# Head and tail of a pipelined GNN kernel rearranged: first transpose, first aggregation, layer-norm shift, last z

**Profiler page.** One profiled execution on the slowest core, in us unless ns is written; L12 is line 12 of the kernel. 1 busy time (PEld: TensorE's weight loads), 2 busy tenths in 40 slices (PEclk: granted clock), 3 DMA queues, 4 the chain that ended last, 5 costly groups with the idle time before them and its releaser, 6 DMA issues.

```text
span 437.6 us, 8225 instructions
## 1 busy us (share of the span) xinstructions
PE 428.1 (98%) x2528; PEld 214.2 (49%) x2528; DVE 344.5 (79%) x738; ACT 344.1 (79%) x621; POOL 334.7 (76%) x309
## 2 busy tenths in 40 slices
PE   8999999999999999999999999999999999999995
PEld 3445444454545555555555454545554545454542
DVE  6888896887978788787887878788797878776665
ACT  6877986888778887788878887788877888776764
POOL 2686699868797887887788787986879778786554
PEclk9999999999999999999999999999999999999999
DMA  8578543694428844387525864268542874345331
GB/s 258 109 170 205 108 115 93 165 221 112 117 73 193 215 98 120 82 213 185 115 76 134 220 149 104 89 167 215 120 120 72 190 208 81 99 96 109 85 74 72
DMA packets 120693, 59.59 MB, mean 136 GB/s; under 512 B 103520, under 2 KB 104544, under 8 KB 120672
## 3 DMA queue, kind: packets, MB, share of 16 engines
q1 hardware_dynamic: 119952, 58.48, 54.7%
q10 hardware_dynamic: 720, 0.86, 0.6%
HBM read 25.76 MB, written 8.39 MB: 78 GB/s over the span
## 4 chain that ended last, share of the span: by engine, by line
PE 87%; DVE 4%; POOL 3%; ACT 2%; DMA 2%; issue 1%; SPq 0%; DVEq 0%; POOLq 0%
PE agg_ps L332 9%; PE n_ps L316 9%; PE r_ps L316 9%; PE r_ps L318 9%; PE r_ps L317 9%; PE z_ps L318 8%; PE z_ps L317 8%; PE z_ps L316 8%; PE n_ps L318 8%; PE n_ps L317 8%; DMA w_raw<-in_packed 1%; POOL p_buf L869 1%; DMA hT<-nat 1%; DVE aggT L653 1%; DVE n_ps L703 1%
## 5 line engine op out<-in xcount | busy, mean ns | idle before, releaser
L869 POOL TENSOR_TENSOR p_buf<-z_buf,h 128x512 f32<-128x512 f32 x96 | 121.3, 1263 | 10.2 <-ACT z_buf L490 9.2
L850 POOL TENSOR_TENSOR hT<-h,hT 128x512 f16<-128x512 f32 x64 | 74.1, 1158 | 62.5 <-ACT hT L501 62.5
L691 DVE SCALAR_TENSOR_TENSOR n_ps<-z_buf,n_ps 128x512 f32<-128x512 f32 x95 | 66.0, 695 | 49.8 <-ACT n_ps L495 49.1
L495 ACT ACTIVATE n_ps<-n_ps,w_raw 128x512 f32<-128x512 f32 x95 | 62.9, 662 | 34.2 <-PE n_ps L318 34.2
L485 ACT ACTIVATE r_buf<-r_ps,bias_rz 128x512 f32<-128x512 f32 x96 | 66.0, 687 | 22.8 <-PE r_ps L318 19.5
L698 DVE TENSOR_TENSOR h<-p_buf,n_ps 128x512 f32<-128x512 f32 x94 | 64.6, 687 | 18.0 <-POOL p_buf L869 15.9
L653 DVE TENSOR_TENSOR aggT<-agg_ps,aggT 128x512 f16<-128x512 f32 x96 | 65.9, 686 | 15.2 <-ACT aggT L481 13.6
L703 DVE SCALAR_TENSOR_TENSOR n_ps<-n_ps,bias_hn,r_buf 128x512 f32<-128x512 f32 x95 | 71.6, 753 | 0.8 <-ACT r_buf L485 0.8
L490 ACT ACTIVATE z_buf<-z_ps,bias_rz 128x512 f32<-128x512 f32 x95 | 65.0, 684 | 1.5
L481 ACT ACTIVATE aggT<-agg_ps 128x512 f16<-128x512 f32 x96 | 56.3, 586 | 8.3 <-PE agg_ps L332 7.6
L332 PEld LDWEIGHTS agg_ps<-adj,nat 128*128 128x128 f16 x768 | 50.9, 98 | 22.7 <-DVE adj L640 0.2
(11 more groups left out here) (103 smaller groups left out, 821.8 us busy)
## 6 DMA issues: line engine op xcount, KB each, us to landing
adj_raw<-in_adj SPq DMA_DIRECT2D x32, 256.0 KB, 3.1
x_out<-in_x_t SPq DMA_DIRECT2D x32, 256.0 KB, 2.9
out<-x_out SPq DMA_DIRECT2D x31, 256.0 KB, 2.2
x_nat<-in_x SPq DMA_DIRECT2D x29, 256.0 KB, 2.9
nat<-hT SPq DMA_TRANSPOSE x64, 3.1
hT<-nat SPq DMA_TRANSPOSE x32, 3.2
x_nat<-in_x ACTq DMA_DIRECT2D x2, 128.0 KB, 2.9
x_nat<-in_x SPq DMA_DIRECT2D x2, 128.0 KB, 2.6
```

The source lines that it names most:

```text
L691: nc.vector.scalar_tensor_tensor(n_ps[:, p, :], z_buf[:, p, :], 1.0, n_ps[:, p, :], ALU.subtract, ALU.mult).then_inc(q_ready, 1)
L850: nc.gpsimd.tensor_tensor(hT[:, l + 1, j, 1, :], h32[:, l + 1, j, :], hT[:, l + 1, j, 0, :], ALU.subtract).then_inc(lo_ready, 1)
L869: made = nc.gpsimd.tensor_tensor(p_buf[:, p, cols], z_buf[:, p, cols], h32[:, l, j, cols], ALU.mult)
```

**Timings so far.**

| what | value |
|---|---|
| measured time, median of 3 runs | 439.59 us (439.14 to 441.25) |
| the profiled execution: its own time, and its span | 439.43 us, 437.6 us |
| PE busy | 428.1 us (98% of the span) |
| DVE busy | 344.5 us (79%) |
| ACT busy | 344.1 us (79%) |
| POOL busy | 334.7 us (76%) |
| chain that ended last, share of PE | 87% |
| granted TensorE clock | 1.00 over the profiled span |

**Task.**

```python
A = (adj != 0).astype(x.dtype)
h = jnp.maximum(_layernorm(x, axis=-1), 0.0)
for i in range(3):
    m = jnp.einsum('bnd,de->bne', h, weight[i])
    aggr = jnp.einsum('bst,bsd->btd', A, m)
    gi = aggr @ w_ih.T + b_ih
    gh = h @ w_hh.T + b_hh
    i_r, i_z, i_n = jnp.split(gi, 3, axis=-1)
    h_r, h_z, h_n = jnp.split(gh, 3, axis=-1)
    r = jax.nn.sigmoid(i_r + h_r)
    z = jax.nn.sigmoid(i_z + h_z)
    n = jnp.tanh(i_n + r * h_n)
    h = (1.0 - z) * n + z * h
x = x + h
```

**Change tried.**

- SP issues the transpose of tile 0's normed state ahead of the loads of x tile 3 and of adjacency tiles 2 and 3, and places the first loads of the next batch ahead of and behind the transpose of tile 1.
- PE runs the first aggregation between fold 0 and folds 1 and 2, and the second group of four warm-up matmuls is gone. ACT and DVE likewise take the first aggregate's high part and rest ahead of tile 1's.
- The layer norm's shift (minus mean times inverse deviation) was one VectorE instruction that waited for GpSimd. Now VectorE negates the mean right after the moments, and GpSimd multiplies it by the inverse deviation, for all 32 tiles.
- In the first steps the cast of adjacency tile 2 goes from GpSimd to VectorE and that of tile 3 the other way, and `agg_lo`, `first_lo`, `wgi_hi` and `split_wgi` change places.
- In the last step z is computed in two halves of 256 columns in two PSUM banks. Both halves of its `last_reset` now come ahead of the last-but-one state's subtraction. GpSimd adds x to the second half of z*h, where VectorE did this in two dependent operations.

The core of the diff (the renamed semaphores and the removed `SHIFT_AT` table are cut):

```diff
--- before.py
+++ after.py
@@ -41,7 +40,7 @@
 POOL_CAST_AT = (None, None, 12, 13)
 
 SECOND = {
-    STATS_AT: (2, 4, 5, 7), MOMENTS_AT: (3, 5, 6, 8), SHIFT_AT: (4, 6, 7, 9),
+    STATS_AT: (2, 4, 5, 7), MOMENTS_AT: (3, 5, 6, 8),
     NORM_AT[0]: (4, 6, 7, 9), NORM_AT[1]: (5, 7, 8, 10), NORM_AT[3]: (6, 8, 9, 11),
...
@@ -192,6 +191,10 @@
         def folded(l):
             return (fold_ps, z_ps, normed_ps[:, 0, :])[l][:, 0:GATES * P]
 
+        def half_z(part):
+
+            return (z_ps if part == 0 else fold_ps)[:, half(part)]
+
         def steps_to(b, t):
             return b * STEPS + (t + 1)
...
@@ -289,14 +296,19 @@
             load_adj(0, 0)
             sp.dma_start(w_raw[:, W_NEXT_AT:PACKED], packed[:, W_NEXT_AT:PACKED]).then_inc(next_loaded, 16)
             load_adj(0, 1)
+
+            sp.wait_ge(head_lo, parts_to(0))
+            turn_into_hT(0)
             load_x(0, 3)
             load_adj(0, 2)
             load_adj(0, 3)
-            for j in range(TILES):
+            load_x(1, 0)
+            sp.wait_ge(head_lo, parts_to(1))
+            turn_into_hT(1)
+            load_x(1, 1)
+            for j in range(2, TILES):
                 sp.wait_ge(head_lo, parts_to(j))
                 turn_into_hT(j)
-                if j < 2:
-                    load_x(1, j)
             for t in range(FIRST):
                 slot(HEAD, 0, t)
             with sp.Fori(0, batches - 3) as b:
@@ -348,7 +360,7 @@
                 wait(pe, h_ready, steps_to(b, t - 2))
                 if kind == HEAD and t == 1:
 
-                    pe.wait_ge(adj_ready[TILES - 1], 1)
+                    pe.wait_ge(adj_ready[2], 1)
                 if final(kind, t):
                     for part in range(2):
                         product(half_n(part), whh, hT[:, l, j, :, half(part)], 2)
@@ -366,10 +378,15 @@
                         product(n_ps[:, t % 2, :], whh, hT[:, l, j], 2).then_inc(head_hidden, 1)
                         pe.wait_ge(fold_copied, 1)
                     wait(pe, z_ready, steps_to(b, t - 1))
-                    product(z_ps[:, :], whh, hT[:, l, j], 1, last=False)
+                    if final(kind, t):
+                        for part in range(2):
+                            product(half_z(part), whh, hT[:, l, j, :, half(part)], 1, last=False)
+                            product(half_z(part), wgi[:, l], agg[:, :, half(part)], 1, first=False).then_inc(z_made, 1)
+                    else:
+                        product(z_ps[:, :], whh, hT[:, l, j], 1, last=False)
                 if live(kind, t + 1):
                     aggregate(kind, b, t + 1)
-                if live(kind, t):
+                if live(kind, t) and not final(kind, t):
                     product(z_ps[:, :], wgi[:, l], agg, 1, first=False).then_inc(z_made, 1)
                 if live(kind, t + 1) and not late:
                     hidden_r(b, t + 1)
@@ -402,11 +419,10 @@
             pe.wait_ge(wih_loaded, 16)
             fold(0)
             keep_warm(WARM_FOLDED)
+            aggregate(HEAD, 0, 0)
             pe.wait_ge(next_loaded, 16)
             fold(1)
             fold(2)
-            keep_warm(WARM_FOLDED)
-            aggregate(HEAD, 0, 0)
             pe.wait_ge(wlo_ready, 1)
             hidden_r(0, 0)
             pe.wait_ge(wlo_ready, 2)
@@ -435,7 +451,7 @@
 
             def norm(kind, b, j, q):
                 if q == 0:
-                    act.wait_ge(shift_ready, made_to(b, j))
+                    act.wait_ge(shift_ready, shifts_to(b, j))
 
                     if kind == HEAD and b == 1 and j < 2:
                         act.wait_ge(head_lo, parts_to(TILES - 2 + j))
...
@@ -502,9 +518,9 @@
 
             def last_z_and_n(b, t):
 
-                act.wait_ge(z_made, steps_to(b, t))
-                for target, part in ((z_buf[:, t % 2, half(0)], 0), (z_ps[:, half(1)], 1)):
-                    nc.scalar.activation(target, z_ps[:, half(part)], ACT.Sigmoid,
+                for target, part in ((z_buf[:, t % 2, half(0)], 0), (half_z(1), 1)):
+                    act.wait_ge(z_made, steps_to(b, t) + part)
+                    nc.scalar.activation(target, half_z(part), ACT.Sigmoid,
                                          bias=bias_rz[:, 1:2], scale=1 / WSCALE).then_inc(z_ready, 1)
                 for target, part in ((half_n(0), 0), (r_buf[:, (t - 1) % 2, half(1)], 1)):
                     act.wait_ge(n_made, steps_to(b, t) + part)
@@ -560,20 +576,21 @@
             whh_hi()
             for q in range(QUAD):
                 head_norm(1, q)
+            agg_hi(0, 0)
             head_first_hi(1)
-            agg_hi(0, 0)
             wgi_hi(0)
             copy_folded(1)
             copy_folded(2)
             act.wait_ge(fold_copied, 2)
             head_norm(2, 0)
+            head_norm(2, 1)
             act.wait_ge(bias_ready, 2)
             r_sigmoid(0, 0)
-            for q in range(1, QUAD):
-                head_norm(2, q)
+            head_norm(2, 2)
+            head_norm(2, 3)
+            head_first_hi(2)
             agg_hi(0, 1)
             z_sigmoid(0, 0)
-            head_first_hi(2)
             tanh(0, 0)
             head_norm(3, 0)
             head_norm(3, 1)
@@ -585,11 +602,12 @@
             z_sigmoid(0, 1)
             tanh(0, 1)
             state_hi(0, 0)
+            wgi_hi(1)
             slot(HEAD, 0, 2)
-            wgi_hi(1)
-            for t in range(TILES - 1, TILES + 2):
+            slot(HEAD, 0, 3)
+            wgi_hi(2)
+            for t in range(TILES, TILES + 2):
                 slot(HEAD, 0, t)
-            wgi_hi(2)
             for t in range(TILES + 2, FIRST):
                 slot(HEAD, 0, t)
             with act.Fori(0, batches - 3) as b:
@@ -613,20 +631,13 @@
                 if part == 1:
                     last.then_inc(stats_made, 1)
 
-            def moments(j):
+            def moments(b, j):
 
                 for q in range(QUAD):
                     last = nc.vector.bn_aggr(mean_var[:, j, q, :], stats[:, j % 2, q, :])
                 last.then_inc(moments_ready, 1)
-
-            def shifted(b, j):
-
-                dve.wait_ge(rstd_ready, tiles_to(b, j))
-                return nc.vector.scalar_tensor_tensor(shift[:, j, :], mean_var[:, j, :, 0], -1.0, rstd[:, j, :],
-                                                      ALU.mult, ALU.mult)
-
-            def negated(b, j):
-                shifted(b, j).then_inc(shift_ready, 1)
+                dve.wait_ge(moments_ready, tiles_to(b, j))
+                nc.vector.tensor_scalar(shift[:, j, :], mean_var[:, j, :, 0], -1.0, None, ALU.mult).then_inc(mean_negated, 1)
 
             def first_lo(b, j):
                 dve.wait_ge(first_hi_ready, made_to(b, j))
@@ -664,24 +675,22 @@
                 p = t % 2
                 first, second = half(0), half(1)
                 dve.wait_ge(z_ready, steps_to(b, t) + 1)
-                nc.vector.tensor_tensor(p_buf[:, p, second], z_ps[:, second], h32[:, l, j, second],
+                nc.vector.tensor_tensor(p_buf[:, p, second], half_z(1), h32[:, l, j, second],
                                         ALU.mult).then_inc(halves_made, 1)
                 dve.wait_ge(n_ready, steps_to(b, t))
                 nc.vector.scalar_tensor_tensor(half_n(0), z_buf[:, p, first], 1.0, half_n(0),
                                                ALU.subtract, ALU.mult).then_inc(q_ready, 1)
                 dve.wait_ge(n_ready, steps_to(b, t) + 1)
-                nc.vector.scalar_tensor_tensor(half_n(1), z_ps[:, second], 1.0, r_buf[:, 1 - p, second],
+                nc.vector.scalar_tensor_tensor(half_n(1), half_z(1), 1.0, r_buf[:, 1 - p, second],
                                                ALU.subtract, ALU.mult).then_inc(q_ready, 1)
                 dve.wait_ge(q_ready, steps_to(b, t))
                 dve.wait_ge(p_ready, steps_to(b, t))
                 nc.vector.tensor_tensor(x_out[:, j, first], p_buf[:, p, first], half_n(0),
                                         ALU.subtract).then_inc(h_ready, 1)
                 dve.wait_ge(q_ready, steps_to(b, t) + 1)
-                dve.wait_ge(xt_loaded[j], loads_to(b + t // STEPS))
-                nc.vector.tensor_tensor(half_n(1), x_out[:, j, second], half_n(1), ALU.subtract).then_inc(w_made, 1)
-                dve.wait_ge(w_made, 1)
-                dve.wait_ge(halves_made, 1)
-                nc.vector.tensor_tensor(x_out[:, j, second], p_buf[:, p, second], half_n(1), ALU.add).then_inc(h_ready, 1)
+                dve.wait_ge(p_ready, steps_to(b, t) + 1)
+                nc.vector.tensor_tensor(x_out[:, j, second], p_buf[:, p, second], half_n(1),
+                                        ALU.subtract).then_inc(h_ready, 1)
 
             def new_state(kind, b, t):
 
@@ -691,7 +700,8 @@
                 nc.vector.scalar_tensor_tensor(n_ps[:, p, :], z_buf[:, p, :], 1.0, n_ps[:, p, :],
                                                ALU.subtract, ALU.mult).then_inc(q_ready, 1)
```

(66 more changed lines are left out.)

**Predicted.** The prediction took the kernel as bound by TensorE almost everywhere, busy for 98% of the span. Gains of 1.2 + 0.4 us in the head and 0.8 us in the tail summed to 2.4 us, giving 437.2 us, range 436.0 to 439.3 us.

**After the run.** Run time went up by 0.61%.

The changed kernel takes 442.37 us (median of 10 runs, 441.99 to 444.03); the kernel before takes 439.66 us beside it (median of 10). The ratio is 1.0061, with a 95% interval from 1.0044 to 1.0077.

The account below looks back on a forecast made before the run.

Parts of the forecast that it names:

- the step that failed: Steady part: moving the layer norm's shift from VectorE to GpSimd, 76% busy, should be worth nothing, as TensorE bounds it.
- The 1.2 us: Head: aggregation ahead of folds 1 and 2 readies the first aggregate product by about 12.3, not 13.52, taking out 1.2 us.
- The 0.4 us: TensorE's remaining waits, 1.5 us for n products and 0.4 for a later transpose: regrouped orders give back about 0.4 us.
- forecast 0.8 us: Last step: second tanh about 0.6 us earlier, a dependent 0.42 us VectorE operation gone, GpSimd limiting the end; 0.8 us in all.
- The feared way to a slower kernel: Head: x tile 3 lands late, adjacency tile 1 is cast over 2 us later, TensorE stalls before the second aggregation; 440.0 us.

**Why the prediction was wrong.**

**The main cause: moving the layer norm's shift from VectorE to GpSimd cost about 5 us.** The shift is minus the mean times the inverse deviation, 128x4 elements for a tile. Before, one VectorE instruction made it. Now VectorE negates the mean one step earlier, ahead of the aggregate's rest, and GpSimd multiplies. With that move undone in the changed kernel from the second batch on, it takes 437.28 us in place of 442.37; with the move alone made in the kernel before, again from the second batch on, that takes 444.99 us in place of 439.35. The prediction put the move at nothing, because TensorE bounds the steady part and GpSimd was 76% busy. This is the step that failed. A share of busy time over the whole run said nothing of the one stretch in each batch where GpSimd runs gapless and TensorE soon waits for what comes behind. The move brings two waits to each batch of the steady part:

- GpSimd's product of 128x4 elements takes 0.20 us and pushes all behind it by 0.33 us. A cast of the adjacency (1.94 us) and two state operations (1.27 us each) follow without a gap, then the new state, then the reset of n, for which TensorE waits: one step in twelve takes 4.76 us where it took 4.46. With the product left out (the shift is then unscaled) that step takes 4.42 us and the kernel 440.24 us.
- VectorE's negation, also of 128x4 elements, takes up to 1.05 us instead of 0.17, as it waits until a running GpSimd operation ends, and it stands ahead of the aggregate's rest, which TensorE needs next: another step takes 4.79 us where it took 4.33. With the negation computed from PSUM, in the same place, it takes 0.16 us, the step 4.33 us, and the kernel 439.88 us.

That wait could have been seen in the trace of the kernel before. There the old shift, just as small, took 603 ns on average, with 152 ns as the shortest and 1200 ns as the longest, against 155 ns for the moments of the same tile. In the steady batches this cost TensorE nothing, because it stood behind the aggregate's rest, where VectorE had time until the next tanh. The prediction took a tiny operation as free wherever it stands.

The old place was not free everywhere, and here the move gained. In the first steps ScalarE waited for the old shift (for 0.59 us at 51.08 us). Steps 10 and 12 take 4.81 and 4.60 us in the kernel before and 4.77 and 4.60 with the old shift in the changed kernel, but 4.33 us each in every kernel with the moved one. That makes about 0.7 us; that the waits of ScalarE are what stretched these two steps is inferred, not tested.

**The head: forecast 1.2 + 0.4 us, found about 1.** The 1.2 us was for the first aggregation ahead of folds 1 and 2, so that the first product on the aggregate starts at 12.3 us. That step was right: it starts at 12.41 us, where it started at 13.52. The 0.4 us was what the regrouped orders should take out of TensorE's later waits, for two resets of n (1.5 us) and a transpose (0.4 us). This term was mis-sized. In the changed kernel the shorter wait for a reset is gone, but the longer one went from 1.03 to 1.29 us, and the later wait for a transpose from 0.37 to 0.58. With the old shift put back TensorE's lead at step 14 was 0.9 us, so on balance the regrouped orders gave nothing. The changed kernel's 1.3 us, and the 1.8 us of the two kernels whose negation does not wait (behind the rest, or from PSUM), hold the gain of the moved shift at steps 10 and 12.

**The tail: forecast 0.8 us, found 0.7.** The forecast was that the second tanh of the last step moves up by 0.6 us and that one dependent VectorE operation goes. From the start of the last aggregation the second tanh started after 6.69 us and now after 6.09, the last subtraction after 8.32 and now after 7.49, and the span ended after 10.9 us and now after 10.2, as also with the old shift put back.

**The feared way to a slower kernel did not come.** It was that x tile 3, loaded behind the transpose, would land late and hold up the cast of adjacency tile 1. The cast started at 13.77 us (14.65 before) and the second aggregation at 14.51 (15.47 before).

So the gains of head and tail are real, and with the old shift they stand alone: 437.28 us, 2.1 us (0.5%) under the kernel before. That this lies so near the forecast of 437.2 us is partly luck: in the profiled executions head and tail give 0.9 and 0.7 us, the span going from 437.6 to 435.9 us, where the forecast had 1.6 and 0.8. In the whole change they were outweighed by two waits of 0.3 and 0.46 us that come back in each batch.

**What to carry to other kernels.**

In a pipelined kernel a loss of 0.8 us in each turn soon outweighs a one-time gain in head and tail (here six turns against some 2 us), so look first at what a change does to the loop, even to its smallest instructions. Engine slack is no licence to move work there: find the stretch where that engine runs gapless and see who waits behind it. When the same small operation shows a mean several times its minimum, it waits for something; find out for what before putting it ahead of work on the critical path.

**What the runs showed of the hardware.**

In the changed kernel 27 of the 32 negations (a tensor_scalar from SBUF to SBUF, 128x4) started while a GpSimd tensor_tensor with two SBUF inputs ran, with 0.35 to 1.03 us of it left. Each ended 0.01 to 0.04 us after it. The other five took 0.17 us. With zeros in PSUM as one input, 26 negations met the same operations and each took 0.16 us. The Trainium skill, in "SBUF — State Buffer", section "Who interferes with whom", says that VectorE and GpSimd share one pair of SBUF ports, that whoever comes first has it for its whole instruction, and that tensor_scalar in a 2-port mode takes it. In "VectorE: DVE Perf Modes", section "Mode 2×_2P — use both read ports for one tensor", the Trainium skill says that this mode needs its input in SBUF. The traces agree: the wait ends with GpSimd's instruction (187.14 against 187.12 us), and it is gone with a PSUM input. They do not show which mode the instruction ran in, and the new form is also another operation (tensor_tensor in place of tensor_scalar), so which of the two differences ends the wait stays open.

The old form, a scalar_tensor_tensor with both inputs in SBUF, waited in the same way behind GpSimd's tensor_tensor: for 1.20 us at 164.09, where the GpSimd operation ended at 165.27 us. It did not wait behind GpSimd's tensor_scalar that casts int32 to float16: at 71.80 us it took 0.15 us in the middle of a cast from 71.00 to 72.94. The Trainium skill, in "SBUF — State Buffer", section "Who interferes with whom", says that a VectorE instruction with two SBUF inputs contends with a GpSimd instruction that reads SBUF; this cast reads SBUF, and the measurement shows no wait there. Timeline of the kernel before:

```profile
71.00 1.94 POOL L838 TENSOR_SCALAR adj<-adj_raw 128x512 f16<-128x512 int32 x1
...
71.80 0.15 DVE L625 SCALAR_TENSOR_TENSOR shift<-mean_var,rstd 128x4 f32<-128x4 f32 x1
```
